# Expert gate and up products made turned, and the projection moved behind the first half of the weighted sum, in a cross-attention and mixture-of-experts kernel

## The edit

In the expert stage VectorE reads the expert's number and copies its gate and up weights (two halves of 128x256) to a fixed buffer, a tile ahead. The gate and up products then take these weights as the stationary operand and the turned rows as the moving one, so that the inner values come out with the inner width on the partitions. Their transpose on TensorE and its copy on VectorE go, and the down product comes one step earlier. TensorE reads one expert number a tile instead of two. The shared stage's wait for the row constants moves ahead of the expert stage. In the attention stage, the projection is made after the first half of the weighted sum instead of ahead of it.

```diff
             def estep(i, r):
+                if live(i, 1, MT):
+
+                    q = (r - 1) % 2
+                    if since(i, 3):
+
+                        dve.wait_ge(s_gu, i - 2)
+                    dve.sem_inc(s_held["dve"], 1)
+                    e = dve.value_load(tile_expert[0:1, bass.ds(i - 1, 1)], min_val=0, max_val=E - 1)
+                    for k in range(DC):
+                        nc.vector.tensor_copy(staged[:, q, k, :], Wgu_sb[k][:, bass.ds(e, 1), :]).then_inc(s_staged, 1)
                 if live(i, 2, MT):
...
-                        dve.wait_ge(s_ehT, i - 3)
+                        dve.wait_ge(s_ydone, i - 3)
...
-                if live(i, 3, MT):
-                    q = (r - 3) % 2
-                    dve.wait_ge(s_ehT, i - 2)
-                    if since(i, 5):
-
-                        dve.wait_ge(s_ydone, i - 4)
-                    nc.vector.tensor_copy(ehidT[:, q, :], ehTP[q][:, 0:P]).then_inc(s_ehTc, 1)
-
+            dve.wait_ge(s_rowc, B * 2)
+            dve.wait_ge(s_late, LATE_LOADS * 16)
             ewalk(dve, estep)
...
-                if live(t, 3, NT):
-                    pe.wait_ge(s_att, t - 2)
-                    if since(t, 4):
-                        pe.wait_ge(s_res, t - 3)
-                    product(outP[:, 0:D], [(attT[:, k, :], Cvo[:, k, :]) for k in range(DC)]).then_inc(s_proj, 1)
                 if live(t, 2, NT):
                     mq = par if j >= 2 else (par + 1) % 2
...
                     beside(i)
+                if live(t, 3, NT):
+                    pe.wait_ge(s_att, t - 2)
+                    if since(t, 4):
+                        pe.wait_ge(s_res, t - 3)
+                    product(outP[:, 0:D], [(attT[:, k, :], Cvo[:, k, :]) for k in range(DC)]).then_inc(s_proj, 1)
                 done = 0
...
-                    know(i, r, 2)
-                    know(i, r, 4)
+                    know(i, r, 3)
                 if live(i, 2, MT):
                     q = r % 2
-                    e_gu = expert[r - 2]
                     pe.wait_ge(s_eturnc, i - 1)
+                    pe.wait_ge(s_staged, i * 2 - 2)
...
-                    product(guP[q][:, 0:2 * F], [(xinT[:, q, k, :], Wgu_sb[k][:, bass.ds(e_gu, 1), :]) for k in range(DC)]).then_inc(s_gu, 1)
+
+                    for w in range(2):
+                        mm = product(guP[q][:, w * P:(w + 1) * P],
+                                     [(staged[:, q, k, w * F:(w + 1) * F], xinT[:, q, k, :]) for k in range(DC)])
+                    mm.then_inc(s_gu, 1)
...
-                if live(i, 4, MT):
-                    q = r % 2
-                    pe.wait_ge(s_ehTc, i - 3)
-                    if since(i, 6):
-                        pe.wait_ge(s_y, i - 5)
-                    product(yP[q][:, 0:D], [(ehidT[:, q, :], Wd_sb[:, bass.ds(expert[r - 4], 1), :])]).then_inc(s_ydone, 1)
                 if live(i, 3, MT):
                     q = (r - 3) % 2
                     pe.wait_ge(s_eh, i * 2 - 4)
                     if since(i, 5):
-                        pe.wait_ge(s_ehTc, i - 4)
-                    pe.transpose(ehTP[q][:, 0:P], ehid[:, q, :], ident[:]).then_inc(s_ehT, 1)
+                        pe.wait_ge(s_y, i - 4)
+                    product(yP[q][:, 0:D], [(ehid[:, q, :], Wd_sb[:, bass.ds(expert[r - 3], 1), :])]).then_inc(s_ydone, 1)
```

More of the change, by code:

```diff
@@ L238, in xattn_moe_kernel @@
         xinT = qT[:].rearrange("p c t -> p (c t)")[:, 0:2 * D].rearrange("p (q c n) -> p q c n", q=2, c=DC)
-        etanh, ehid, ehidT = (xnT[:, 0, 0:2 * P].rearrange("p (q n) -> p q n", q=2),
-                              xnT[:, 0, 2 * P:4 * P].rearrange("p (q n) -> p q n", q=2),
-                              xnT[:, 1, 0:2 * P].rearrange("p (q n) -> p q n", q=2))
+        etanh, ehid = (xnT[:, 0, 0:2 * P].rearrange("p (q n) -> p q n", q=2),
+                       xnT[:, 0, 2 * P:4 * P].rearrange("p (q n) -> p q n", q=2))
+        staged = xn[:].rearrange("p (q c) f -> p q (c f)", q=2).rearrange("p q (c f) -> p q c f", c=DC)
         flat_probT = probT[:].rearrange("p c n -> p (c n)")
@@ L247, in xattn_moe_kernel @@
         guP = [scoreP[:, 512 * i:512 * i + 512] for i in range(2)]
-        ehTP = [scoreP[:, 512 * i:512 * i + 512] for i in range(2, 4)]
         yP = [pvP, outP]
@@ L311, in xattn_moe_kernel @@
         s_eturnc = sem("expert_rows_copied")
+        s_staged = sem("expert_gate_up_staged")
         s_gu = sem("gate_up_done")
@@ L314, in xattn_moe_kernel @@
         s_eh = sem("expert_hidden_step")
-        s_ehT = sem("expert_hidden_turned")
-        s_ehTc = sem("expert_hiddenT_copied")
         s_ydone = sem("expert_out_product")
@@ L823, in estep @@
                         act.wait_ge(s_eh, i * 2 - 6)
-                    nc.scalar.activation(etanh[:, q, :], guP[q][:, 0:F], ACT.Tanh, scale=0.5).then_inc(s_eact, 1)
+                    nc.scalar.activation(etanh[:, q, :], guP[q][:, 0:P], ACT.Tanh, scale=0.5).then_inc(s_eact, 1)
                 if live(i, 0, MT):
@@ L1083, in estep @@
             def estep(i, r):
+                if live(i, 1, MT):
[6 more added lines that the diff above has]
+                        nc.vector.tensor_copy(staged[:, q, k, :], Wgu_sb[k][:, bass.ds(e, 1), :]).then_inc(s_staged, 1)
                 if live(i, 2, MT):
                     q = r % 2
-                    g, u = guP[q][:, 0:F], guP[q][:, F:2 * F]
+                    g, u = guP[q][:, 0:P], guP[q][:, P:2 * P]
                     dve.wait_ge(s_eact, i - 1)
                     if since(i, 4):
-                        dve.wait_ge(s_ehT, i - 3)
+                        dve.wait_ge(s_ydone, i - 3)
                     nc.vector.scalar_tensor_tensor(out=ehid[:, q, :], in0=etanh[:, q, :], scalar=1.0, in1=g,
@@ L1170, in _ @@
                 indices(h, h)
-            dve.wait_ge(s_rowc, B * 2)
             dve.wait_ge(s_ln2p, B * LNK2)
@@ L1390, in estep @@
                     expert.clear()
-                    know(i, r, 2)
-                    know(i, r, 4)
+                    know(i, r, 3)
                 if live(i, 2, MT):
                     q = r % 2
-                    e_gu = expert[r - 2]
                     pe.wait_ge(s_eturnc, i - 1)
+                    pe.wait_ge(s_staged, i * 2 - 2)
                     if since(i, 4):
                         pe.wait_ge(s_eh, i * 2 - 6)
-                    product(guP[q][:, 0:2 * F], [(xinT[:, q, k, :], Wgu_sb[k][:, bass.ds(e_gu, 1), :]) for k in range(DC)]).then_inc(s_gu, 1)
+                    for w in range(2):
+                        mm = product(guP[q][:, w * P:(w + 1) * P],
+                                     [(staged[:, q, k, w * F:(w + 1) * F], xinT[:, q, k, :]) for k in range(DC)])
+                    mm.then_inc(s_gu, 1)
                 if r < BODY - 1:
-                    know(i + 1, r + 1, 2)
-                    know(i + 1, r + 1, 4)
+                    know(i + 1, r + 1, 3)
                 if live(i, 0, MT):
```

## What the kernel has to compute

```python
def _read(query, mem_state, top_k, Wq, bq, Wk, bk, Wv, bv, Wo, bo):
    q = query @ Wq.T + bq
    k = mem_state @ Wk.T + bk
    v = mem_state @ Wv.T + bv
    scores = jnp.einsum('btd,bsd->bts', q, k) * scale
    vals, idx = jax.lax.top_k(scores, top_k)          # top_k = 32
    masked = jnp.full_like(scores, -jnp.inf)
    scores = masked.at[b_ix, t_ix, idx].set(vals)
    attn = jax.nn.softmax(scores, axis=-1)
    ctx = jnp.einsum('bts,bsd->btd', attn, v)
    return ctx @ Wo.T + bo

def _L0_ffn_ref(x, Wr, Wg, Wu, Wd, Sg, Su, Sd):
    xf = x.reshape(T, d)
    shared = jax.nn.silu(xf @ Sg) * (xf @ Su) @ Sd
    probs = jax.nn.softmax(xf @ Wr, axis=-1)
    topk_p, topk_i = jax.lax.top_k(probs, K)          # K = 2
    cw = jnp.zeros((T, n_exp), x.dtype).at[jnp.arange(T)[:, None], topk_i].add(topk_p)
    def step(acc, ew):
        wg, wu, wd, c = ew
        y = jax.nn.silu(xf @ wg) * (xf @ wu) @ wd
        return (acc + y * c[:, None], None)
    ...

x = x + _read(_layernorm(x), ctx_1024, 32, ...)
x = x + _L0_ffn_ref(_layernorm(x), ...)
```

## The kernel as it stood

| | |
|---|---|
| median of 3 runs | 1613.61 us (1613.57 to 1615.37) |
| profiled execution, its span | 1610.84 us, 1609.1 us |
| granted TensorE clock, mean share | 0.975 |
| busy over the span | PE 93%, PEld 72%, DVE 81%, ACT 52%, POOL 45% |
| attention, 800 to 850 us | PE 48.93, DVE 47.53, ACT 30.40, POOL 28.98 of 50 us |
| experts, 1200 to 1250 us | PE 47.71, PEld 36.91, DVE 21.62, ACT 26.00 of 50 us |
| the chain that ended last | PE 50%, issue 27%, DVE 18% |

### One profiled run, no edit

One profiled execution on the slowest core, in us unless ns is written; L12 is line 12 of the kernel. 1 busy time (PEld: TensorE's weight loads), 2 busy tenths in 40 slices (PEclk: granted clock), 3 DMA queues, 4 the chain that ended last, 5 costly groups with the idle time before them and its releaser, 6 DMA issues.

```text
span 1609.1 us, 30329 instructions
## 1 busy us (share of the span) xinstructions
PE 1496.9 (93%) x8549; PEld 1161.0 (72%) x8550; DVE 1299.2 (81%) x2247; ACT 842.4 (52%) x1609; POOL 716.5 (45%) x930
## 2 busy tenths in 40 slices
PE   6799999999999999999999999986499999989997
PEld 4477877878777787777877778776377777756664
DVE  0999999999999999999999999993444444458877
ACT  3456666665656666666656666653155555521111
POOL 3234354655546555565555655545400000047775
PEclk9899999999999999999999999997699999999999
DMA  5001102012020120211202112024554444334444
GB/s 167 1 1 54 55 14 68 28 55 82 14 68 28 54 81 14 68 38 44 81 14 68 54 31 64 19 61 128 160 159 144 145 145 150 124 91 134 145 134 147
DMA packets 111584, 126.02 MB, mean 78 GB/s; under 512 B 10296, under 2 KB 103279, under 8 KB 111471
## 3 DMA queue, kind: packets, MB, share of 16 engines
q1 hardware_dynamic: 77230, 71.08, 14.5%
q0 software_dynamic: 12352, 33.59, 6.8%
q10 hardware_dynamic: 21888, 19.93, 3.7%
HBM read 78.42 MB, written 46.14 MB: 77 GB/s over the span
## 4 chain that ended last, share of the span: by engine, by line
PE 50%; issue 27%; DVE 18%; POOL 2%; ACT 2%; DVEq 1%; DMA 1%; SPq 0%; ACTq 0%; POOLq 0%
PE scoreP L1192 22%; PE pvP L1282 7%; PE outP L1192 5%; DVE work L1004 5%; PE pvP L1192 4%; PE turnP L1192 4%; DVE work L1015 3%; DVE best L1010 3%; DVE work L967 3%; PE turnP L1235 2%; PE turnP L1410 2%; PE turnP L1276 1%; POOL expert_in L560 1%; PE scoreP L1423 1%; PE turnP L1439 1%
## 5 line engine op out<-in xcount | busy, mean ns | idle before, releaser
L1282 PE MATMUL pvP<-probT,mem 128*128 128x128 f32 (+1 forms) x3328 | 427.0, 276 | 0.0
L1282 PEld LDWEIGHTS pvP<-probT,mem 128*128 128x128 f32 (+1 forms) x3328 | 404.9, 193 | 3.8 <-ACT probT L757 0.2
L1192 PE MATMUL scoreP<-memT,qT 128*128 128x512 f32 (+1 forms) x1024 | 356.0, 500 | 1.7 <-ACT work L734 1.7
L1010 DVE MAX8 best<-work 128x8 f32<-128x1601 f32 x192 | 349.8, 1822 | 9.4 <-DVE work L1004 3.0
L569 POOL TENSOR_TENSOR work<-work 128x1024 f32<-128x1024 f32 (+1 forms) x128 | 220.5, 1744 | 218.0 <-ACT work L768 216.4
L1192 PEld LDWEIGHTS scoreP<-memT,qT 128*128 128x128 f32 x1024 | 188.5, 189 | 146.7 <-issue 123.1
L643 POOL DMA_INDIRECT work<-expert_out,gidx x128 | 126.4, 987 | 327.9 <-issue 308.5
L1015 DVE MATCH_REPLACE8 work<-best,work 128x1601 f32<-128x1601 f32 x128 | 231.8, 1811 | 0.4 <-issue 0.4
L757 ACT ACTIVATE probT<-turnP 128x512 f32<-128x512 f32 (+1 forms) x256 | 124.8, 515 | 142.9 <-PE turnP L1276 142.8
L1091 DVE SCALAR_TENSOR_TENSOR xnT<-xnT,scoreP 128x128 f32<-128x128 f32 x144 | 41.4, 288 | 141.9 <-ACT xnT L824 141.9
L993 DVE MAX8 best<-work 128x8 f32<-128x1601 f32 x64 | 115.9, 1811 | 47.8 <-ACT work L734 47.6
(11 more groups left out here) (169 smaller groups left out, 2282.6 us busy)
## 6 DMA issues: line engine op xcount, KB each, us to landing
mem<-in_ctx_dram SPq DMA_DIRECT2D x16, 1536.0 KB
mem<-expert_in SPq DMA_DIRECT2D x144, 128.0 KB, 2.0
expert_out<-work ACTq DMA_DIRECT2D x144, 128.0 KB, 1.7
res<-in_x_dram SPq DMA_DIRECT2D x16, 512.0 KB, 7.1
out_dram<-res SPq DMA_DIRECT2D x15, 512.0 KB, 3.2
expert_in<-xn,slot_i POOLq DMA_INDIRECT x128, 2.4
memT<-in_L_ffn_Wd_dram SPq DMA_DIRECT2D x2, 1024.0 KB, 8.2
work<-expert_out,gidx POOLq DMA_INDIRECT x128, 2.8
```

Source lines behind the costliest of these rows:

```text
L1010: nc.vector.max(b8, rest[:, q, :]).then_inc(s_topk, 1)
L1192: mm = pe.matmul(to, lhsT, rhs, start=(n == 0), stop=(n == len(terms) - 1))
L1282: mm = pe.matmul(pvP[:, h * P:(h + 1) * P], mem[0:rows(c), mq, c, h * P:(h + 1) * P], probT[0:rows(c), c, :], start=(c == 0), stop=(c == S ...
```

## Forecast, written ahead of the run

It took TensorE and VectorE to bind in turn in attention, and TensorE in the expert stage; +22 us in attention and -13 us in the experts gave about +9 us: 1623 us, range 1601 to 1641 us.

## Measured

Change in run time: +2.7%.

The changed kernel takes 1657.97 us (median of 4, 1656.12 to 1659.27) beside 1614.05 us for the kernel before on the same chip: a ratio of 1.027, with the interval 1.0252 to 1.0288. It is slower by 44 us. The profiled execution has a span of 1654.2 us against 1609.1 us.

What follows compares the result with a forecast made beforehand.

Steps and rivals of the forecast that it cites:

- Attention, +22 us: Attention stage: moved projection opens about 0.65 us idle per step, 2.6 us a batch; net about 1.5, +22 us over 15 batches.
- TensorE's saving in the expert stage, -13 us: Expert stage: eight 128-column passes, 0.90 us for 0.86, less turning 0.11 and load 0.03; about 0.09 us a tile, -13 us.
- VectorE has room for two copies and a register load.: Expert stage: VectorE, 21.62 of 50 us busy, can take the new work unless it passes about 0.9 us.
- The turns of the loop: Expert stage: the loop's turns, included in the -13 us over 144 tiles with no size of their own.
- The way to the other side: Attention's light steps: VectorE's pace hides new idle time, experts save 0.1 us a tile; about 1599 us; chance of faster 0.25.

## Looking back

### Why the prediction was wrong

It forecast 1623 us, from 1601 to 1641 us, as +22 us in attention and -13 us in the expert stage. The direction was right; the kernel came out at 1657.97 us, outside the range, and the expert stage is why.

**What made the kernel slower.** Two causes of nearly one size. In attention (+23.3 us), the projection had covered ScalarE's copy of turned probabilities; putting it back alone took 18.8 us off the changed kernel. In the expert stage (+23.2 us), the new work made VectorE the pace, in two ways. The read of the expert's number stood in the open for 0.65 us in every tile of 1.75 us, which ate what TensorE had saved: the first 46 tiles took 79.1 us, against 78.8 us before. And VectorE's loop body, grown from 148 to 316 instructions, was fetched again at each of four turns, which left VectorE silent for 5.3 to 5.5 us, and TensorE idle for 3.7 us at the first; the four parts of the stage that hold a turn grew by 5.2 to 6.3 us each, which is nearly all of the loss. With the projection in its old place, moving the read alone behind the issue of the copies took 30.0 us off, shortening VectorE's loop alone to 8 tiles took 20.6 us off, and both took 42.6 us off.

**Attention, +22 us.** The step held. It said that about 0.65 us of idle time would open in every step, 2.6 us a batch, that 1.0 us of waiting for the residual would come back, and that the net of 1.5 us a batch would count almost whole. The trace shows 0.54 us of idle time in 23 of 24 steps (0.70 us counted from where the next pass could have started), the wait for the residual gone, and VectorE's wait for scores up by 1.6 us a batch. The stage ended 23.3 us later, 20.2 us of which went when the projection was put back; the other 3 us are open.

**TensorE's saving in the expert stage, -13 us.** It was eight passes of 128 columns for four of 256, less one transpose and one register load, 0.09 us a tile (its terms add up to 0.10, and no row stood behind the 0.03 us for the load). The mechanism held. In the first 24 tiles, ahead of the loop, a tile took 1.63 us before and 1.54 us with VectorE's read hidden; in the loop it was about 1.69 us before. With VectorE's two costs removed the stage is 15.0 us shorter than before. That this is near 13 is partly luck, as 144 tiles of 0.09 to 0.15 us would be 13 to 22 us and the turns of the loops cost other amounts than before. None of it showed in the changed kernel.

**"VectorE has room for two copies and a register load."** This step failed. It took the idle 28 of 50 us as room and set about 0.9 us a tile as the bound, but never added up the new cycle. The two copies take 0.50 us and the read 0.65 us, 1.15 us together, and the two products 0.6 us: 1.75 us, above TensorE's 1.69. The read was put at 0.03 us on TensorE and was given no price on VectorE, where it stood behind the last product with nothing else issued. When it was placed behind the issue of the copies, the same read cost nothing that can be seen.

**The turns of the loop.** This term failed too: the turns were put in with the saving and given no price. Instead each came to about 7.5 us over the pace of the tiles, against 3.1 us in the kernel before: the gap, and then TensorE at a low granted clock (0.50, which is 1.2 GHz, for 5.3 us behind the first turn) after it had stood idle for 3.6 us. That VectorE's loop would grow to more than twice its instructions could be read from the diff and was not priced. From 1250 to 1405 us the instruction queue moved 17 packets in the changed kernel, some of them in each of VectorE's silences; it moved none in the kernel before (148 instructions in the loop) and none with the loop of 8 tiles (108). The Trainium skill ("Runtime: NRT & Kernel Launch", section "Instruction fetch mechanics") says that most engines hold two blocks of 256 instructions and that a taken branch to a block no longer held has to fetch it first. The runs agree that a turn can stand still for a fetch. But 316 instructions are fewer than two blocks, and no run here shows why they were not kept, or how long a loop may be.

**The way to the other side.** It was that VectorE's pace would hide the new idle time of attention. It did not: VectorE's own wait for scores rose from 8.2 to 17.9 us in six batches.

### What to carry to other kernels

When an idle engine is given new work inside a loop, write down its new cycle in order, with every register read and wait, and compare that with the pace; the idle share alone says little. Read a register while the engine still has queued work, right behind the issue of something long, and not between the last result and the next instruction that needs the number. An instruction that seems to cost a slot may be covering another engine's latency: before moving it, look at what the next instruction waits for. And count the instructions of a loop body when it grows: here a shorter unrolling of one engine alone was faster with four times the turns.

### What the runs showed of the hardware

- A read of a register from SBUF on VectorE, with the instructions around it, left 0.65 us without work when nothing was queued, and nothing visible when two copies of 0.29 us had been issued ahead of it.
- A VectorE loop of 316 instructions had a gap of 5.3 to 6.1 us at its turns, with instruction packets moving in it; one of 108 instructions had 1.1 us, of which 0.65 us is the read, and no such packets.
- After TensorE had stood idle for 3.6 us, its granted clock was 0.50 for 5.3 us, and eight passes took 2.07 us instead of 1.10. Behind the other three turns its mean over some 5.5 us was 0.69, 0.50 and 0.70.
- Float32 passes of 128 columns with a weight load each ran at 0.11 us from start to start, against 0.21 us for 256 columns: the form with twice as many weight loads cost TensorE next to nothing more (eight passes 0.89 us, from 1217.10 us to the start of the next instruction, against 0.86 us for four).
